# A Mamba-2 block: the first half of z ahead of the states, the scores ahead of the recurrence

**Trace summary.** The page is one execution under the profiler, slowest core; times in us unless marked ns, Lnnn a source line. Parts: engine busy times, 40 slices in busy tenths (PEclk is TensorE's granted clock), DMA queues, the critical chain, the costliest instruction groups (busy, mean ns, idle before and its releaser), DMA issues.

```text
span 1649.5 us, 33153 instructions
## 1 busy us (share of the span) xinstructions
PE 1608.0 (97%) x9852; PEld 1364.6 (83%) x9852; DVE 1233.2 (75%) x2233; ACT 1001.4 (61%) x1973; POOL 804.6 (49%) x507
## 2 busy tenths in 40 slices
PE   5699999999999999999999999999999999999999
PEld 5488888888888888888888888888888888888887
DVE  4878884788748886588766888478874888658873
ACT  4467753677537774477635776267752777437762
POOL 4736760476505673066622666037650567306752
PEclk9799999999999999999999999999999999999999
DMA  7154422244303442034311432124320434203521
GB/s 190 53 142 109 115 63 49 69 128 106 77 7 110 100 118 61 22 104 124 90 48 48 115 105 72 48 69 123 112 78 7 109 101 118 61 17 101 133 59 52
DMA packets 95751, 140.85 MB, mean 85 GB/s; under 512 B 35697, under 2 KB 35825, under 8 KB 95601
## 3 DMA queue, kind: packets, MB, share of 16 engines
q1 hardware_dynamic: 95008, 139.94, 31.5%
q10 hardware_dynamic: 720, 0.62, 0.1%
HBM read 135.18 MB, written 5.34 MB: 85 GB/s over the span
## 4 chain that ended last, share of the span: by engine, by line
PE 94%; DVE 4%; ACT 1%; issue 1%; DMA 0%; SPq 0%; DVEq 0%; ACTq 0%
PE ps L966 45%; PE ps L1189 19%; PE ps L1154 7%; PE ps L1143 6%; PE ps L1130 6%; PE ps L1112 4%; PE ps L1074 3%; PE ps L1017 1%; DVE y_lo L913 1%; PE ps L985 1%; PE ps L1173 1%; DVE b_T L696 1%; DMA acc<-x_dram 0%; PE ps L976 0%; ACT b_T L454 0%
## 5 line engine op out<-in xcount | busy, mean ns | idle before, releaser
L336 POOL TENSOR_TENSOR w_lo<-w_raw,w_hi 128x512 fp32r<-128x512 f32 x145 | 188.5, 1303 | 682.4 <-ACT w_hi L450 664.4
L966 PE MATMUL ps<-xn_hi,w_hi 128*128 128x512 f32 x1160 | 471.8, 407 | 0.0
L966 PE MATMUL ps<-xn_hi,w_lo 128*128 128x512 f32 x1160 | 453.9, 391 | 0.0
L966 PE MATMUL ps<-xn_lo,w_hi 128*128 128x512 f32 x1160 | 452.5, 390 | 0.0
L574 ACT ACTIVATE ps<-rows,vec 128x128 f32<-128x128 f32 x1024 | 308.9, 354 | 78.1 <-DVE ys L899 45.9
L966 PEld LDWEIGHTS ps<-xn_hi,w_lo 128*128 128x128 f32 x1160 | 218.1, 188 | 48.1
L966 PEld LDWEIGHTS ps<-xn_lo,w_hi 128*128 128x128 f32 x1160 | 219.2, 189 | 39.3
L966 PEld LDWEIGHTS ps<-xn_hi,w_hi 128*128 128x128 f32 x1160 | 218.7, 189 | 39.8 <-issue 1.2
L913 DVE TENSOR_TENSOR y_lo<-ys,y_hi 128x512 fp32r<-128x512 f32 x112 | 92.3, 830 | 145.9 <-ACT y_hi L623 145.9
L696 DVE SCALAR_TENSOR_TENSOR xc<-ps,cpar,xc 128x511 f32<-128x511 f32 (+2 forms) x234 | 174.9, 748 | 22.2 <-ACT xc L454 16.7
L623 ACT ACTIVATE y_hi<-ys 128x512 fp32r<-128x512 f32 x112 | 69.1, 629 | 192.7 <-PE ps L1189 192.0
(11 more groups left out here) (149 smaller groups left out, 2497.6 us busy)
## 6 DMA issues: line engine op xcount, KB each, us to landing
w_raw<-w_in_dram SPq DMA_DIRECT2D x143, 256.0 KB, 3.4
yoff<-exp_cumsum SPq DMA_DIRECT2D x128, 224.0 KB, 3.6
rows<-cumsum_rows SPq DMA_DIRECT2D x64, 256.0 KB, 3.7
wo_raw<-w_out_dram SPq DMA_DIRECT2D x64, 256.0 KB, 2.6
rows<-cumsum_rows SPq DMA_DIRECT2D x64, 192.0 KB, 3.9
rows<-cumsum_rows SPq DMA_DIRECT2D x64, 128.0 KB, 3.8
rows<-cumsum_rows SPq DMA_DIRECT2D x64, 64.0 KB, 4.2
pair_vectors<-ys SPq DMA_DIRECT2D x1, 2112.0 KB, 6.5
```

Source lines behind the costliest of these rows:

```text
L336: eng.tensor_tensor(w_lo[slot][:, :], w_raw[slot][:, :], w_hi[slot][:, :].bitcast(F32), ALU.subtract).then_inc(lo_ready[slot], 1)
L966: ins = eng.matmul(dst[:, h, :], w[slot][:, kt * P:(kt + 1) * P], a[:, kt, h * HALF:(h + 1) * HALF], start=(kt == 0 and n == 0), stop=(kt ...
```

**Starting point.**

- median of 3 runs (lowest, highest): 1654.0 us (1651.95, 1654.3)
- the profiled execution: time, span: 1651.62 us, 1649.5 us
- granted TensorE clock, mean: 0.995
- busy, share of the span: PE, DVE, ACT, POOL: 97%, 75%, 61%, 49%
- share of the chain that ended last: PE, DVE, ACT, issue: 94%, 4%, 1%, 1%
- PE's waits for other engines after the start-up: L1189, L1074, L1143: 4.7, 0.5, 0.3 us in all

**Reference program.**

```python
x = hidden                                        # (1, 1024, 512)
xn = layernorm(x)
gate, xBC, dt = split(xn @ in_proj_w.T)           # 8192, 8192 + 2*8*128, 128 columns
xBC = silu(causal_conv4(xBC) + conv_b)
xs_, B, C = split(xBC)                            # 128 heads of 64; 8 groups of 128 states
dt = softplus(dt + dt_bias);  a = -exp(A_log) * dt
# the scan over time, in chunks:
Y_diag = ((C @ B.T) * exp(segment_sum(a))) @ (xs_ * dt)
states = B.T @ (decay * xs_ * dt)                 # one per chunk
states = recurrence over the chunks(states)
Y_off  = (C @ states) * exp(cumsum(a))
y = (Y_diag + Y_off + D * xs_) * silu(gate)
y = group_rmsnorm(y) * norm_w                     # groups of 1024 channels
out = x + y @ out_proj_w.T + (xn @ dequantised(ffn_w).T + ffn_b)
```

**Patch.** TensorE projects the first half of z right after the x of the next pair, ahead of the new states, and the second half between the new states and the state output. The state output and the diagonal part now follow one another. VectorE makes the second head's scores ahead of the recurrence, where they stood behind it. ScalarE takes the silu of the next x behind both halves of z and behind the high part of the next z weight, where it stood between the halves of z.

```diff
@@ scalar, pair
                     eng.activation(zs[:, half * HALF:(half + 1) * HALF], ft[:, half * HALF:(half + 1) * HALF],
                                    ACT.Silu).then_inc(z_ready, 1)
-                    if half == 0 and followed(g, p):
-                        silu(x_next, conv_no(g, p))
                 if followed(g, p):
                     split_hi(0, slot_no(g, p) + 1)
+                    silu(x_next, conv_no(g, p))
@@ vector, pair
                     taps_of(x_next, fa, 0, cp, conv_no(g, p))
 
+                scores(1)
                 dve.wait_ge(yoff_done, START + q)
                 dve.wait_ge(states_ready, q * 2 + 1)
                 eng.tensor_copy(st[:, 0, :], fn[:, 0:CH]).then_inc(s_step, 1)
...
-                scores(1)
                 if followed(g, p):
                     taps_of(x_next, fa, 1, cp, conv_no(g, p))
@@ tensor, pair
+                pe.wait_ge(xs_ready, q * 2 + 1)
+                project(ps_t, 0, slot_no(g, p), (0,))
                 pe.wait_ge(ffn_added, 8)
                 pe.wait_ge(yoff_scaled, START + q)
                 pe.wait_ge(xs_ready, q * 2 + 1)
                 new_states(range(CPB))
                 pe.wait_ge(xs_ready, q * 2 + 2)
                 new_states(range(CPB, NCH - 1))
-                project(ps_t, 0, slot_no(g, p), (0,))
+                project(ps_t, 0, slot_no(g, p), (1,))
 
                 pe.wait_ge(s_step, q * 13 + 13)
                 for c in range(1, NCH):
                     ins = eng.matmul(fn[:, c * CH:(c + 1) * CH], st[:, c - 1, :], c_T[:, c * CH:(c + 1) * CH],
                                      start=True, stop=True)
                 ins.then_inc(yoff_done, 1)
-                project(ps_t, 0, slot_no(g, p), (1,))
```

**Estimate beforehand.** The prediction took TensorE to bound the kernel (busy 97% of the span). One projection start saved in each of 64 pairs, taken as 8 us off 1654, gave 1646 us, range 1640 to 1653.

**Outcome.** The edit hardly moved the run time (+0.49%).

The changed kernel takes 1661.5 us (median of 5 runs, 1659.57 to 1662.46) against 1654.0 us before (median of 5, 1651.95 to 1654.3). The ratio of the runs is 1.0049, 95% interval 1.0037 to 1.006: it is slower by half a per cent. Granted clock: 0.995 in both.

The account below looks back on a forecast made before the run.

Parts of the forecast that it names:

- TensorE bounds the pair: Whole kernel: TensorE is busy 97% of the span, so only gaps between its instructions or a new wait can matter.
- Each start of a projection run costs 0.16 us: TensorE entering projection matmuls: three runs per pair become two, saving 10 us at most, 6 us by first matmuls; taken 8.
- my price: TensorE's cost for each start of a projection run, 0.16 us, fitted from runs of 24 and 12 projection matmuls.
- The recurrence stays hidden: VectorE's recurrence (2.39 us) is covered by the second half of z (2.86 us); next x has 0.4 us left.
- VectorE's 1.96 us of idle time ahead of its last addition are mostly used up: VectorE, late in the pair: the states start about 2.7 us later, which takes most of this idle time.
- The strongest way to end slower: Next x finished 0.3 us after TensorE wants to transpose it, in each of 64 pairs: 1665 us; slower had chance 0.10.

**Why the prediction was wrong.**

**Main cause of the measured outcome.** The kernel became 7.5 us slower (1654.0 to 1661.5). Of this, 6.8 us stand in the seven group ends, from the last pair of one group to the first of the next (546.9 us against 540.1 in the traces), and 0.3 us inside the groups. At each group end TensorE waits 0.9 us (6.2 us in all) for VectorE's scaling of the state output, and the gated y comes 0.4 us later. VectorE comes late because its instruction `wo_lo` (low part of the output weights) now runs at the same time as GpSimd's `w_lo` (low part of the next z weight) and takes 1.58 us instead of 0.74: the change moved `wo_lo` 1.6 us later in the pair and `w_lo` 1.5 us earlier. With `w_lo` moved away, and `wo_lo` at the same place of the pair, `wo_lo` fell back to 0.74 us and the kernel took 1654.5 us (ratio to before 1.0008, 0.9998 to 1.0018). With VectorE's scaling put ahead of `wo_lo`, which removes the lateness in another way and parts the two as well, it took 1653.8 us (1.0002, 0.9992 to 1.0011). In both, pairs inside a group stayed at 17.05 us, so the loss was not there.

**"TensorE bounds the pair": right.** Inside a group no new wait arose, and a pair takes 17.05 us after 17.03.

**"Each start of a projection run costs 0.16 us, so one fewer in 64 pairs saves 8 us": wrong, the step that cost the gain.** Even with the loss at the group ends removed, the kernel is no faster than before (1653.8 us). I fitted a start cost to runs of 24 and 12 matmuls, and took it for a price that vanishes with the start. Joining x and the first half of z did shorten those two, from 8.42 to 8.30 us, and the second half of z takes 2.86 us where, ahead of the diagonal part, it took 2.91. But the state output, now followed by the diagonal part, took 1.66 us where it had taken 1.48. Balance: -0.12 - 0.05 + 0.18 = about +0.01 us in a pair; measured +0.02. With a third start put in again at another place, the short matmuls ahead of it shrank from 1.48 to 1.39 us, and the pair took 17.06 us instead of 17.05. So the number of starts has next to no price here.

The starts of single matmuls show what the 0.18 us are. Fourteen matmuls of the state output at their spacing of 0.11 us make about 1.56 us. Ahead of a projection they take only 1.48, since it starts 0.03 us behind the last of them and not 0.11. The projection pays that back in its second matmul, which comes 0.32 us behind the first where 0.23 is its spacing. So a start behind the state output is given 0.08 us and charged 0.09, and my price counted only what the projection shows. Ahead of the diagonal part the fourteen take 1.66 us, since the diagonal part starts 0.21 us behind the last of them: 0.09 us above the spacing. That entry was paid before the change too, behind the second half of z (0.32 us against 0.23), so it is neither saved nor added. With the diagonal part put ahead of the state output the 0.09 us appeared on the other side of the state output, behind its first matmul, and the pair took 17.04 us. Taking up two semaphore waits earlier changed nothing (1.65 us). Why the border with the diagonal part costs 0.09 us stays open: its weights, for one, have 64 columns where those of all its neighbours have 128, and no run changed that.

**"The recurrence stays hidden, and the next x is ready at S + 7.4 where TensorE needs it at S + 7.8", with S the start of the new states: right.** With the states starting at S = 816.07 the next transposes could start at 823.97, S + 7.9, the silu ended at 823.27, S + 7.2, and TensorE never waited for the recurrence or for the transposes' input.

**"VectorE's 1.96 us of idle time ahead of its last addition are mostly used up": the step that missed the loss.** I added up VectorE's queue with the durations that its instructions had in their old places, and followed only the branch to the silu. The branch to the scaling, which only the group end waits for at once, I did not follow. By old durations it ends at 823.85 (824.69 - 0.84), just ahead of TensorE's 823.97; with the collision it ends 0.7 us behind it. The strongest way to end slower that I named was the silu, at 1665 us; that wait never came, and the one that came sits at 7 places and not at 64. That 1661.5 us lies near 1665 is chance.

The Trainium skill, "SBUF — State Buffer", section "Who interferes with whom", says that a VectorE instruction with two inputs in SBUF contends with a GpSimd instruction that reads SBUF, and that, outside its two-port modes, one with at most one SBUF input does not contend. The traces agree in which instructions suffer: `wo_lo` reads two SBUF operands and started 0.24 us behind GpSimd's `w_lo` (822.10 against 821.86), it took 1.58 us, and GpSimd's kept its 1.28. The last addition (one operand in PSUM) overlapped `w_lo` where that was moved later, and stayed at 1.28 us. The same page of the Trainium skill, section "SBUF: two separate sides", says that whichever starts first gets the shared ports for its whole instruction while the other fully blocks. In all 63 pairs of the changed kernel where the two meet, `wo_lo` ends 0.55 us behind the end of `w_lo`, however early it had started. That fits a wait for GpSimd's end, but the rest is 0.55 us and not the full 0.74.

**What to carry to other kernels.**

When a reorder leaves an engine's idle time "just used up", take the durations at the new place: see which instruction of another engine will run beside each, and follow every branch that leaves the engine, also those that someone waits for only at a loop's end. And a cost read at the boundary of two runs of matmuls is a price only if the whole period shortens with it; compare the period, not the piece, and where a piece changed, look at which of its single matmuls moved.

**What the runs showed of the hardware.**

- VectorE's 128x512 operation with both inputs in SBUF took 0.74 us alone and 1.58 us beside GpSimd's subtraction of 1.28 us that had begun 0.24 us before it; GpSimd was not slowed. In one pair it began 0.41 us behind GpSimd's and took 1.42 us; in both cases it ended 0.55 us behind GpSimd's end.
- First matmuls of 512 columns behind short ones show 0.48 us instead of 0.39, yet one more such start in a pair lengthened it by 0.01 us: behind the state output the projection starts 0.03 us after the last short matmul instead of 0.11, and its second matmul comes at 0.32 us instead of 0.23.
- Entering the matmuls with 64-column weights cost 0.09 us above the spacing, behind a projection (0.32 us against 0.23) and behind 128-column matmuls (0.21 against 0.11) alike. Behind them, with the state output following, the second matmul of the state output came 0.21 us after the first, against 0.11.
